# Product banks placed singly between the parts of layer 1 and layer 2

## The diff under test

For pairs 1 to 6 the four product banks of tile 0 are issued one by one, each behind a chunk of layer 1 and its turn; they stood together behind the four chunks. Layer 2 is cut into four parts of two source matmuls, and each part is followed by one product bank of tile 1; it stood whole between the products of tile 0 and of tile 1. ACT copies a bank of tile 0 behind each chunk's other copies. The points to which POOL's gathers are held move with them. The first pair keeps its order of products, and in the last pair tile 0's products stay in the middle of layer 1.

```diff
@@ keep_back @@
                     elif (t, f) == (0, 10):
-                        pool.wait_ge(mlp_full, chunk + M1 // 2)
+                        pool.wait_ge(gram_full, grams + 1)
                     elif (t, f) == (0, 12):
-                        pool.wait_ge(mlp_full, chunk + M1)
+                        pool.wait_ge(mlp_full, chunk + M1 - 1)
                     elif (t, f) == (1, 2):
                         pool.wait_ge(gram_full, grams + TILE_GRAMS)
                     elif (t, f) == (1, 4):
-                        pool.wait_ge(mlp_full, chunk + M1 + TILES)
+                        pool.wait_ge(gram_full, grams + TILE_GRAMS + TILE_GRAMS // 2)
                     elif (t, f) == (1, 6):
-                        pool.wait_ge(gram_full, grams + TILE_GRAMS + TILE_GRAMS // 2)
+                        pool.wait_ge(gram_full, grams + TILE_GRAMS + TILE_GRAMS - 1)
@@ TensorE @@
+            def layer2_half(p, n):
+                if n == 0:
+                    pe.wait_ge(mlp_taken, p * M1 + M1)
+                t, first = divmod(n * M1 // 2, M1)
+                for k in range(first, first + M1 // 2):
+                    last = nc.tensor.matmul(mlp_ps[t][:, 0:HID2], h1[:, k, t * P:(t + 1) * P], w2_sb[:, k, :],
+                                            start=k == 0, stop=k == M1 - 1)
+                if n % 2 == 1:
                     last.then_inc(mlp_full, 1)
...
                     for m in range(M1):
                         layer1(p - 1, m)
                         turn(p, 1, m)
+                        if p < LAST:
+                            gram_bank(p, 0, m)
                         if p == LAST and m == M1 // 2 - 1:
                             gram_products(p, 0)
                 if p == 0:
                     spread_rows()
-                if p < LAST:
+                if p == 0:
                     gram_products(p, 0)
-                if 0 < p < LAST:
-                    layer2(p - 1)
-                gram_products(p, 1)
+                for n in range(TILE_GRAMS):
+                    if 0 < p < LAST:
+                        layer2_half(p - 1, n)
+                    gram_bank(p, 1, n)
@@ ACT @@
                     for m in range(M1):
                         take_layer1(chunk, m)
                         take_turned(p, 1, m)
+                        if p < LAST:
+                            take_gram_bank(p, 0, m)
...
-                if p < LAST:
+                if p == 0:
                     take_gram(p, 0)
+                if p < LAST:
                     place_dense(p)
                 take_gram(p, 1)
```

More of the change, by code:

```diff
@@ L561, in turn, with gram_bank @@
                 last.then_inc(turned, 1)
+            def gram_bank(p, t, i):
+                if i == 0:
+                    pe.wait_ge(emb_taken, tile_end(p, t))
+                a = p * PAIR_GRAMS + t * TILE_GRAMS + i
+                if a >= GRAM_BANKS:
+                    pe.wait_ge(gram_taken, a - GRAM_BANKS + 1)
+                ps = gram_ps[a % GRAM_BANKS]
+                for b in range(GROUPS_A_BANK):
+                    group = i * GROUPS_A_BANK + b
+                    for half in range(HALVES):
+                        first = group * QUARTERS + half * ABREAST
+                        samples = emb[:, t, first:first + ABREAST, :].rearrange("d s f -> d (s f)")
+                        last = nc.tensor.matmul(
+                            ps[half * HALF_ROWS:half * HALF_ROWS + GRAM_COLS, b * GRAM_COLS:(b + 1) * GRAM_COLS],
+                            samples, samples, start=True, stop=True)
+                last.then_inc(gram_full, 1)
             def gram_products(p, t):
-                pe.wait_ge(emb_taken, tile_end(p, t))
                 for i in range(TILE_GRAMS):
[L567 to L580, removed]
+                    gram_bank(p, t, i)
             def layer1(p, m):
@@ L598, in layer2 @@
             def layer2(p):
[L600 to L604, removed]
+                for n in range(TILE_GRAMS):
+                    layer2_half(p, n)
+            def layer2_half(p, n):
[6 more added lines that the diff above has]
+                if n % 2 == 1:
                     last.then_inc(mlp_full, 1)
@@ L816, in take_turned, with take_gram_bank @@
                                ps[:, 0:size * P].rearrange("d (f b) -> d b f", f=size)).then_inc(emb_taken, 1)
+            def take_gram_bank(p, t, i):
+                if (t, i) == (0, 0) and p > 0:
+                    act.wait_ge(products_out, p * QUARTERS * 16)
+                a = p * PAIR_GRAMS + t * TILE_GRAMS + i
+                act.wait_ge(gram_full, a + 1)
+                g0 = t * GROUPS + i * GROUPS_A_BANK
+                nc.scalar.copy(
+                    gram[0:GRAM_PART, :, :, g0:g0 + GROUPS_A_BANK].rearrange("r s j g -> r (s j) g"),
+                    gram_ps[a % GRAM_BANKS][0:GRAM_PART, 0:GROUPS_A_BANK * GRAM_COLS].rearrange(
+                        "r (g c) -> r c g", c=GRAM_COLS)).then_inc(gram_taken, 1)
             def take_gram(p, t):
-                if t == 0 and p > 0:
-                    act.wait_ge(products_out, p * QUARTERS * 16)
                 for i in range(TILE_GRAMS):
[L823 to L829, removed]
+                    take_gram_bank(p, t, i)
             def take_layer1(chunk, m):
@@ L882, in _ @@
                     act.wait_ge(table_split, NO * GRAM_BANKS)
+                if p == 0:
+                    take_gram(p, 0)
                 if p < LAST:
-                    take_gram(p, 0)
                     place_dense(p)
```

## The computation

```python
e = stack([tbl_f[ids[:, f]] for f in range(27)], axis=1)      # 2048 x 27 x 128
interactions = einsum('bnd,bmd->bnm', e, e)
i, j = triu_indices(27, k=1)
z = interactions[:, i, j]                                     # 2048 x 351
h = concatenate([z, dense_ctx], axis=1)
h = maximum(h @ W_top1 + b_top1, 0.0)                         # 367 x 512
h = maximum(h @ W_top2 + b_top2, 0.0)                         # 512 x 256
y = h @ W_top3                                                # 256 x 1
```

## The kernel as it stood

| | |
|---|---|
| time, median of 3 runs | 484.63 us (484.33 to 488.94) |
| profiled execution | 485.44 us, span 483.6 us |
| mean granted TensorE clock | 0.88 |
| TensorE matmul busy | 401.5 us, 83% |
| VectorE, ScalarE, GpSimd busy | 46%, 37%, 50% |
| chain that ended last | PE 72%, issue 13%, unknown queue 5%, ACT 4%, DVE 4% |
| L577 small product matmuls | x2048, 90.7 us busy, 50.7 us idle before them, 45.6 of it "issue" |
| L603 layer 2 | x112, 37.4 us busy |
| L594 layer 1 | x168, 41.1 us busy |

### One profiled run, no edit

One profiled execution on the slowest core, in us unless ns is written; L12 is line 12 of the kernel. 1 busy time (PEld: TensorE's weight loads), 2 busy tenths in 40 slices (PEclk: granted clock), 3 DMA queues, 4 the chain that ended last, 5 costly groups with the idle time before them and its releaser, 6 DMA issues.

```text
span 483.6 us, 8200 instructions
## 1 busy us (share of the span) xinstructions
PE 401.5 (83%) x3484; PEld 322.8 (67%) x3484; DVE 223.0 (46%) x158; ACT 177.1 (37%) x304; POOL 243.2 (50%) x263
## 2 busy tenths in 40 slices
PE   5977495759978898689978898689977898688997
PEld 2545485648857677477766676567766677567986
DVE  5783572509921394019921395018931295014110
ACT  5352553333332433215342442315232352314642
POOL 6667446331563655645563656645562656545000
PEclk9969587859996999699996999589996999688999
DMA  7933492125310464145710464155611465135050
GB/s 183 212 85 95 114 225 77 50 56 126 110 46 22 84 154 108 39 55 135 163 44 24 75 161 112 39 53 135 161 45 27 58 140 95 34 45 128 23 90 17
DMA packets 53981, 44.06 MB, mean 91 GB/s; under 512 B 39810, under 2 KB 43983, under 8 KB 53945
## 3 DMA queue, kind: packets, MB, share of 16 engines
q1 hardware_dynamic: 43993, 26.52, 25.0%
q0 software_dynamic: 8192, 16.79, 15.5%
q10 hardware_dynamic: 1760, 0.22, 0.3%
HBM read 36.43 MB, written 7.09 MB: 90 GB/s over the span
## 4 chain that ended last, share of the span: by engine, by line
PE 72%; issue 13%; another core or an unknown queue 5%; ACT 4%; DVE 4%; DMA 1%; SPq 0%; DVEq 0%; ACTq 0%
PE emb_ps L549 18%; PE emb_ps L551 16%; PE gram_ps L577 16%; PE mlp_ps L603 8%; PE mlp_ps L594 6%; PE emb_ps L560 6%; DVE table_lo L731 2%; DVE onehot L715 2%; ACT emb L815 1%; ACT gram L826 1%; ACT h L835 1%; PE mlp_ps L648 1%; DMA gram<-tbl_rows 1%; PE emb_ps L621 1%
## 5 line engine op out<-in xcount | busy, mean ns | idle before, releaser
L523 POOL DMA_INDIRECT rows<-tbl_rows,idx x256 | 242.4, 947 | 200.9 <-issue 64.0
L715 DVE TENSOR_TENSOR onehot<-ids_b,row_id 125x2048 fp32r<-125x2048 int32 x72 | 159.3, 2282 | 80.8 <-PE emb_ps L551 56.1
L549 PE MATMUL emb_ps<-onehot,table_hi 125*128 125x512 f32 (+1 forms) x400 | 157.9, 401 | 21.0 <-issue 12.1
L551 PE MATMUL emb_ps<-onehot,table_lo 125*128 125x512 f32 (+1 forms) x400 | 151.2, 384 | 1.0 <-issue 0.8
L577 PE MATMUL gram_ps<-emb 128*54 128x54 f32 x2048 | 90.7, 235 | 50.7 <-issue 45.6
L577 PEld LDWEIGHTS gram_ps<-emb 128*54 128x54 f32 x2048 | 75.1, 146 | 67.6 <-issue 60.7
L549 PEld LDWEIGHTS emb_ps<-onehot,table_hi 125*128 125x128 f32 x400 | 81.7, 204 | 45.1 <-issue 24.2
L551 PEld LDWEIGHTS emb_ps<-onehot,table_lo 125*128 125x128 f32 x400 | 81.9, 205 | 13.3 <-issue 2.5
L826 ACT COPY gram<-gram_ps 118x432 f32<-118x432 f32 x64 | 33.3, 520 | 142.4 <-remote 93.2
L747 DVE TENSOR_TENSOR mlp_ps<-mlp_ps,rows 128x256 f32<-128x256 f32 x14 | 6.1, 433 | 138.3 <-PE mlp_ps L603 138.3
L815 ACT COPY emb<-emb_ps 128x512 f32<-128x512 f32 x64 | 45.2, 707 | 12.3 <-remote 7.6
(11 more groups left out here) (42 smaller groups left out, 103.2 us busy)
## 6 DMA issues: line engine op xcount, KB each, us to landing
ids_b<-ids_onehot SPq DMA_DIRECT2D x33, 256.0 KB
products<-gram SPq DMA_DIRECT2D x28, 216.0 KB
gram<-tbl_rows SPq DMA_DIRECT2D x9, 480.0 KB
rows<-tbl_rows,idx POOLq DMA_INDIRECT x256
z<-products SPq DMA_DIRECT2D x14, 126.0 KB
h<-tbl_rows SPq DMA_DIRECT2D x2, 480.0 KB
z<-products SPq DMA_DIRECT2D x7, 112.0 KB
w_sb<-w SPq DMA_DIRECT2D x1, 768.0 KB
```

The lines of the kernel that those rows point to most:

```text
L523: pool.indirect_dma_start(out=rows[:, t, f, :], out_offset=None, in_=gathered_tables[f], in_offset=bass.IndirectOffsetOnAxis(ap=idx[:, p, ...
L549: nc.tensor.matmul(ps[:, 0:width], table_hi[0:ROWS, k, j, :], columns[:, c, :], start=j == 0, stop=False)
L551: last = nc.tensor.matmul(ps[:, 0:width], table_lo[0:ROWS, k, j, :], columns[:, c, :], start=False, stop=j == ROWS_PER - 1)
L715: nc.vector.tensor_tensor(onehot[0:ROWS, seq % ONEHOT_RING, :].rearrange("p (j b) -> p j b", b=width), *operands, ALU.is_equal).then_inc(o ...
```

## Timing with the edit

Run time went up by 2.4%.

The change made the kernel slower: 495.64 us (median of 10 runs, 492.48 to 505.29) against 484.48 us (median of 10, 479.85 to 488.94), a ratio of 1.0236 with a 95% interval of 1.0189 to 1.0283. The ratio is that of the fast runs alone: two of the ten after the change (505.03 and 505.29 us) fell into a slower state. The profiled execution took 494.74 us, with a span of 492.9 us and a mean granted clock of 0.902.

The account below looks back on a forecast made before the run. The prediction took TensorE to bound the stretch from layer 1 to the lookups. Saving 8 us in each of six pairs gave 48 us, or 436.6; with a few us given back, 439 us, range 422 to 466.

Parts of the forecast that it names:

- TensorE bounds the stretch, and the stretch gets shorter: From layer 1 to the next lookups: TensorE is the limit, and 23.2 us replace a mean 31.2, 8 us less a pair.
- Layer 1 with tile 0's banks: First part of the stretch: layer 1 with its turns keeps 7.0 us, and each product bank adds 1.58 us.
- layer 2 with tile 1's banks: Second part of the stretch: layer 2 takes about 3.6 us, and each product bank adds 1.58 us.
- the ones for the banks: Eight product banks of a pair, at tile 1's pace: 1.58 us each, 12.6 us together.
- layer 2 at full clock: Layer 2 of a pair: 6.08 us at a granted clock of 0.59 becomes about 3.6 us.
- A long run of small matmuls exhausts what the sequencer has ready, and the idle time brings the clock down: Tile 0's 128 product matmuls: their length as one run halves the clock; runs of 32 behind denser work keep it up.
- Against the gain, stores, loads of z and POOL's gathers must fit a shorter period, which costs a few us: Whole pair: this other work must fit a period 8 us shorter, so a few us of the gain are given back.
- The way to a slower kernel that was named: Layer 1: small matmuls hold the clock at half, 7.0 us becomes 14, six pairs cost 42 us more; slower had chance 0.05.

## Looking back

### Why the prediction was wrong

The prediction was 439 us, range 422 to 466, from 8 us saved in each of six pairs; the kernel took 495.6 us where it had taken 484.5.

**The main cause.** The change moved the points at which POOL may gather, along with the order of TensorE. Four gathers that had been let go at half of tile 1's product banks are let go at the third of the four; when they are done, the last bank is done too, and the next four follow at once. Where POOL had gathered four, paused 1.35 us and gone on, it now gathers eight or more without a pause, beside the last product bank and the first lookups, in all six pairs; before, no pair had such a run there. Beside such a run TensorE's lookups are reported late: in pair 3 the first one-hot buffer was reported free 3.5 us after its matmuls stand as ended in the trace, where it had been 1.3 us, and the third 8.4 us. So DVE can't refill its three buffers and TensorE runs out of columns. The lookups of the six pairs took 168.4 us instead of 133.0. With that run broken by two later waits of POOL, and everything else of the change kept, they took 142.4 us and the kernel 474.8 us, 2.1% less than before the change. The new order of layer 2 alone, with its holds, took 509.1 us; the new order of layer 1 alone, with its holds, took 469.6 us. The new order with POOL's former waits was not run, so what the order alone would have cost is not shown.

**TensorE bounds the stretch, and the stretch gets shorter.** Right in kind, mis-sized: 8 us less a pair were forecast, from 31.2 to 23.2 us, and the mean went from 31.3 to 27.4 us, 3.9 us less. Layer 1 with tile 0's banks came out near its forecast, 14.1 us for 13.3; layer 2 with tile 1's banks took 13.4 us where 9.9 were forecast (11.9 before the change). The terms that failed are the ones for the banks, 1.58 us each at the pace of tile 1, and for layer 2 at full clock. Without gathers a single bank's matmuls take 0.94 us, but with them ACT took a bank of tile 0 up to 5.5 us after its last matmul, and TensorE waits for that as it has only two banks. The clock was 1.00 in pair 4's layer 1 as forecast, but 0.78 in its layer 2.

**A long run of small matmuls exhausts what the sequencer has ready, and the idle time brings the clock down.** This was the reason given for the slow products and layer 2, and it is wrong. In the kernel before the change, with POOL's gathers left out, the two runs of 128 took 3.42 and 3.37 us at a granted clock of 1.00, and layer 2 between them 3.65 us; the whole stretch took 17.5 us. In the last pair, 128 products of tile 0 between chunks of layer 1 took 3.42 us, and the prediction put that down to where they stand; POOL has no more gathers by then, and without gathers they take the same 3.42 us behind the chunks. The last pair differs from the others both in its order and in having no gathers beside it, and the prediction took the difference that the change would bring. The clock was 0.51 in pair 4 of the kernel before while TensorE was busy 4.94 of 8.85 us, and 1.00 throughout the same stretch without gathers, so the fall of the clock was a result of the gathers too. The Trainium skill, TensorE: Matmul & The Clock Gate, in its part on the clock gate, has the clock fall after TensorE has been idle; these rows agree.

**Against the gain, stores, loads of z and POOL's gathers must fit a shorter period, which costs a few us.** This was the right place and the wrong size: the sum kept the lookups as they were and gave back 2.4 us for all of this (436.6 us became 439). It was taken as a matter of how much work must fit the period, and not of when POOL pauses. The lookups of the six pairs lost 35.4 us; the stretch ahead of them gained 23.6. That is 11.8 us lost, against 11.2 us measured for the whole kernel.

**The way to a slower kernel that was named** (the clock at half in layer 1 too, so that layer 1 takes twice as long, 527 us) did not happen: the granted clock in pair 4's layer 1 is 1.00. Its chance of 0.05 stood for the wrong risk; the diff moves four holds of POOL, two of them around tile 1, and none was costed.

### What to carry to other kernels

When an order of one engine is changed and waits of another are moved "to match", work out the second engine's new timeline as carefully as the first: a wait that is already met when its engine gets there is no pause any more, and two groups become one. A part of the kernel that takes less time (here the last pair) differs in more than one way from the rest; list all of them before one is taken as the reason. And take a pair of parts apart before a change is judged as a whole: here one half was worth -2.9% and the other +5.4%.

### What the runs showed of the hardware

Beside indirect gathers by POOL, TensorE's small fp32 product matmuls come out late, although the two share no data. In the kernel before, ACT took tile 1's banks of pair 3 2.3 us apart, and the last one 3.7 us behind the third, at full clock (timeline of ACT):

```profile
265.62 0.52 ACT L826 COPY gram<-gram_ps 118x432 f32<-118x432 f32 x1 [5.34 <-PE gram_ps L577]
267.95 0.52 ACT L826 COPY gram<-gram_ps 118x432 f32<-118x432 f32 x1 [1.81 <-remote]
270.26 0.52 ACT L826 COPY gram<-gram_ps 118x432 f32<-118x432 f32 x1 [1.79 <-remote]
274.00 0.52 ACT L826 COPY gram<-gram_ps 118x432 f32<-118x432 f32 x1 [3.22 <-remote]
```

Without gathers a bank takes 0.86 us, and ACT takes it 0.05 to 0.10 us after its last matmul. Leaving the gathers of six of the eight pairs out took the kernel from 484 to 388 us (one run without them).

The delay at the lookups is larger beside a long unbroken run. In the kernel before, with a pause and then six gathers beside the first lookups, the first one-hot buffer was reported 1.3 to 1.6 us late in five of six pairs and 0.1 us in the sixth; with the long run broken by two later waits, 2.4 to 3.6 us. In the kernel after, beside runs of eight or ten, it was 2.6 to 4.2 us late in five pairs and 9.3 us in the sixth, and the latest report of a pair was 6.8 to 9.3 us late. Beyond eight the delay didn't grow: with all of the last ten gathers held until the first lookup, in runs of ten or twelve, the latest report of a pair was 6.3 to 7.6 us late. The last product bank doesn't fit the rule, being taken 3.5 us late before the change and 2.6 to 3.3 us after it. The kernel before had a long run too, ten gathers from 287.7 to 299.9 us beside layer 1: the third chunk's matmuls stand as ended at 296.60 us, and ACT takes it at 301.85 us:

```profile
301.85 0.47 ACT L835 ACTIVATE h<-mlp_ps,columns 128x256 f32<-128x256 f32 x1 [2.90 <-remote]
```

In the kernel after, the latest reports came 1.2 to 2.1 us after POOL next paused. What passes between the two engines was not found. It stays open whether the matmuls are late or only their semaphores, and whether POOL's instructions do it or the traffic of 128 rows of 512 bytes that each starts: no run separates them.
